# Second attention of a gated two-layer block: where the maxima, their transpose, the query halves and the values stand in a round

### What does this kernel compute?

```python
q = _heads(concat([ssm_states, hidden_states], -1) @ Wq, H)       # H = 32 heads of 16
k, v = _heads(hidden_states @ Wk, HK), _heads(hidden_states @ Wv, HK)   # HK = 8 groups
ssm_k, ssm_v = _heads(ssm_states @ Wsk, HK), _heads(ssm_states @ Wsv, HK)
kcat, vcat = concat([rep(ssm_k), rep(k)], 2), concat([rep(ssm_v), rep(v)], 2)
scores = einsum('bhqd,bhkd->bhqk', q, kcat) / sqrt(D) + bias
scores = where(mask, scores, -inf)              # a window of 64 keys back, in both halves
o = einsum('bhqk,bhkd->bhqd', softmax(scores), vcat)
x = x + tanh(g) * (o.reshape(B, T, HID) @ Wo)
```

### What was edited?

The loop has nine maxima instead of twelve; the other seven stand in the tail, three of them between `otr2` and `fc`. The transpose of the maxima, `mtr`, comes after `fc` and right before the second query half `q` 1, and the transposes of `xn` come last instead of before `fc`; so one buffer `xnT` does instead of two. The values stand four units behind the scores instead of two, with a ring of six buffers of probabilities instead of five.

```diff
-    PAIRS_G, UNITS, RING, LAG = GROUPS // 2, 16, 5, 2
+    PAIRS_G, UNITS, RING, LAG = GROUPS // 2, 16, 6, 4
...
-    xnT = [sb(f"w_xnT{i}", [P, KT, SEQ]) for i in range(2)]
+    xnT = sb("w_xnT", [P, KT, SEQ])
...
-    order = steps("gather", [0], 3) + merge(units(range(UNITS)) + steps("pv", [UNITS // 2 - 1], 0), maxima[:12]) \
-        + norm[:1] + steps("q", [0], 2) + maxima[12:13] + norm[1:2] + outs[:1] + maxima[13:14] + outs[1:] + norm[2:] \
-        + maxima[14:] + steps("kv", [0], 2) + steps("mtr", [0], 1) + steps("otr2", [0], 0) + steps("xn", [0], 3) \
-        + steps("fc", [0], 0) + steps("q", [1], 2)
+    order = steps("gather", [0], 3) + merge(units(range(UNITS)) + steps("pv", range(UNITS // 2 - 2, UNITS // 2), 0), maxima[:9]) \
+        + norm[:1] + steps("q", [0], 2) + maxima[9:10] + norm[1:2] + outs[:1] + maxima[10:11] + outs[1:] + norm[2:] \
+        + maxima[11:12] + steps("kv", [0], 2) + maxima[12:13] + steps("otr2", [0], 0) + maxima[13:] + steps("fc", [0], 0) \
+        + steps("mtr", [0], 1) + steps("q", [1], 2) + steps("xn", [0], 3)
```

More of the change, by code:

```diff
@@ L864, in step @@
                     act.wait_ge(full[jobs.slot(j)], jobs.before(b, j) + 1)
-                    nc.scalar.activation(xnT[par][:, :, :].rearrange("p k (t q) -> p t k q", t=BT),
+                    nc.scalar.activation(xnT[:, :, :].rearrange("p k (t q) -> p t k q", t=BT),
                                          banks(*j).rearrange("p t (k q) -> p t k q", k=KT), ACT.Copy).then_inc(done[jobs.slot(j)], 1)
@@ L933, in step @@
                         for k in range(QK):
-                            rhs = ctxT[:, k, :] if k < KT else xnT[par][:, k - KT, :]
+                            rhs = ctxT[:, k, :] if k < KT else xnT[:, k - KT, :]
                             op = nc.tensor.matmul(banks("q", n)[:, 0, e * SEQ:e * SEQ + SEQ], wq[:, k, 2 * n + e, :],
@@ L943, in step @@
                         for k in range(KT):
-                            for i, lhs in enumerate((ctxT, xnT[par])):
+                            for i, lhs in enumerate((ctxT, xnT)):
                                 nc.tensor.matmul(banks("kv", n)[i * KBLK:i * KBLK + KBLK, 1, kb * P:kb * P + P],
@@ L947, in step @@
                                                  start=(k == 0), stop=(k == KT - 1))
-                    for i, rhs in enumerate((ctxT, xnT[par])):
+                    for i, rhs in enumerate((ctxT, xnT)):
                         for k in range(KT):
```

### Where does the old version spend its time?

How to read it: one execution, slowest core, us unless ns; L and a number is a source line. 1 busy time by engine, 2 the same in 40 slices (tenths; PEclk the granted TensorE clock), 3 DMA queues, 4 the chain that set the end, 5 groups by cost and what they waited for, 6 DMA issues and landing times. The chain is left out here.

```text
span 1764.6 us, 23090 instructions
## 1 busy us (share of the span) xinstructions
PE 1400.6 (79%) x8945; PEld 918.1 (52%) x8966; DVE 863.7 (49%) x1319; ACT 681.6 (39%) x780; POOL 205.1 (12%) x178
## 2 busy tenths in 40 slices
PE   3488888888644999999467898999899883788975
PEld 3444444543444888888255566556566431333432
DVE  2455556554252344443315444444543514878873
ACT  1054554435312343433000422422331434787783
POOL 0000001000005222320120100100100001212200
PEclk8699999998855999999777999999999896889887
DMA  6332334421314544551362332342233104000000
GB/s 174 97 83 63 67 76 82 83 46 51 124 48 150 172 146 163 179 186 67 127 140 38 78 73 43 69 75 53 58 54 52 20 1 150 0 25 12 12 24 24
DMA packets 103309, 140.48 MB, mean 80 GB/s; under 512 B 63029, under 2 KB 67941, under 8 KB 99385
## 3 DMA queue, kind: packets, MB, share of 16 engines
q1 hardware_dynamic: 96938, 120.34, 26.3%
q0 software_dynamic: 5760, 18.88, 3.7%
q10 hardware_dynamic: 528, 0.09, 0.0%
HBM read 80.32 MB, written 23.07 MB: 59 GB/s over the span
## 5 line engine op out<-in xcount | busy, mean ns | idle before, releaser
L827 DVE TENSOR_REDUCE w_neg_max<-ps 128x4 f32<-128x1024 f32 x128 | 155.1, 1222 | 106.6 <-PE ps L973 106.4
L375 DVE TENSOR_REDUCE c_neg_max<-ps 128x4 f32<-128x1024 f32 x128 | 155.4, 1223 | 50.6 <-PE ps L509 50.0
L896 ACT ACTIVATE w_probs<-ps 128x1024 f32<-128x1024 f32 (+1 forms) x128 | 112.6, 919 | 87.9 <-PE ps L994 85.5
L447 ACT ACTIVATE c_probs<-ps 128x1024 f32<-128x1024 f32 x128 | 124.7, 1035 | 39.1 <-PE ps L527 39.0
L968 PE MATMUL ps<-w_kT,w_qT 50*128 50x256 f32 x512 | 71.7, 364 | 49.3 <-DVE w_neg_max L827 18.9
L509 PE MATMUL ps<-c_kT,c_qT 48*128 48x256 f32 x512 | 63.7, 338 | 54.9 <-DVE c_neg_max L375 39.1
L509 PEld LDWEIGHTS ps<-c_kT,c_qT 48*128 48x128 f32 x512 | 41.6, 201 | 106.1 <-DVE c_neg_max L375 52.4
L968 PEld LDWEIGHTS ps<-w_kT,w_qT 50*128 50x128 f32 x512 | 45.3, 208 | 81.4 <-issue 35.9
L873 ACT ACTIVATE w_q_hi<-ps 128x512 fp32r<-128x512 f32 x16 | 9.6, 598 | 179.9 <-PE ps L935 179.9
L1939 PE MATMUL ps<-f_w,f_xqT 128*128 128x512 bf16 x246 | 75.8, 460 | 1.5 <-issue 1.2
L538 PE MATMUL ps<-c_probs,c_v_tok 128*32 128x512 f32 x512 | 73.9, 652 | 2.3 <-ACT c_probs L447 2.3
(11 more groups left out here) (285 smaller groups left out, 2855.4 us busy)
## 6 DMA issues: line engine op xcount, KB each, us to landing
m_wgu<-in_m_wgu SPq DMA_DIRECT2D x8, 1408.0 KB, 6.1
y_d<-m_y SPq DMA_DIRECT2D x8, 1280.0 KB, 6.3
c_qT<-c_q_hi SPq DMA_DIRECT2D x64, 128.0 KB, 4.6
c_w_raw<-in_f_w SPq DMA_DIRECT2D x8, 1024.0 KB, 6.8
m_w_raw<-in_f_w SPq DMA_DIRECT2D x8, 1024.0 KB, 6.8
w_qT<-w_q_hi SPq DMA_DIRECT2D x256, 32.0 KB, 2.1
m_wd<-in_m_wd SPq DMA_DIRECT2D x8, 768.0 KB, 6.7
c_ctxT<-in_ctxT SPq DMA_DIRECT2D x8, 512.0 KB, 3.8
```

The source lines that it names most:

```text
L375: nc.vector.tensor_reduce(neg_max[:, t, :, 2 * ip:2 * ip + 2, gi], banks(*j).rearrange("p r (i k) -> p r i k", i=2), AX.X, ALU.max, negate ...
L447: nc.scalar.activation(probs[:, n % RING, :, :], banks(*j), ACT.Exp).then_inc(done[jobs.slot(j)], 1)
L827: nc.vector.tensor_reduce(neg_max[:, :, a, gi, qb:qb + 2], banks(*j)[:, :, 0:2 * COLS].rearrange("p r (e k) -> p r e k", e=2), AX.X, ALU.m ...
L896: nc.scalar.activation(probs[:, n % RING, :, 0:cols], banks(*j)[:, :, 0:cols], ACT.Exp).then_inc(done[jobs.slot(j)], 1)
```

### How fast was the old version?

| what | value |
|---|---|
| time, median of 3 runs | 1773.14 us (1762.97 to 1773.66) |
| profiled execution | 1766.38 us, span 1764.6 us |
| TensorE busy over the span | 1400.6 us, 79% |
| VectorE, ScalarE busy | 863.7 us (49%), 681.6 us (39%) |
| granted TensorE clock, mean | 0.894 |
| one round's loop, of a round in the middle | 1176 to 1204 us |
| second query half's last matmuls before it start | 1174.22 us, 1.89 us for eight |
| first query half's first matmul behind it | 1203.98 us |
| context load of that round, from issue to landing | 3.7 us |
| eight xn transposes; one maximum's matmuls | about 1.1 us; about 0.85 us |

### What happened to the run time?

Change in run time: -1.2%.

| | before | changed |
|---|---|---|
| median | 1768.06 us (4 runs, 1760.64 to 1773.66) | 1744.66 us (4 runs, 1740.88 to 1751.02) |
| profiled execution | 1766.38 us, span 1764.6 | 1745.37 us, span 1743.6 |
| second attention, from its first VectorE copy to its last update of x | 864.30 to 1455.51: 591.2 us | 863.78 to 1431.18: 567.4 us |
| seven rounds, from the first to the last ScalarE copy of transposed maxima | 967.75 to 1407.63: 439.9 us | 969.87 to 1390.76: 420.9 us |
| five rounds in the middle, from the second to the seventh such copy | 1029.77 to 1354.08: 324.3 us | 1034.50 to 1343.37: 308.9 us |

The ratio is 0.988, with a 95% interval of 0.984 to 0.992: 23 us less. A second set of runs gave 0.9912 (0.9881 to 0.9943). The whole of the difference lies in the second attention: it is 591.2 - 567.4 = 23.8 us shorter, the profiled executions as wholes 21.0.

What follows compares the result with a forecast made beforehand. TensorE was taken as the bound in the second attention's steady rounds, so only waits and lost clock could go: 11.3 + 10 + 5.5 - 6 = 21 us, from 1773 to 1752, stated as 1750 us; range 1738 to 1766.

Steps and rivals of the forecast that it cites:

- The main cause: Ninth maximum in the loop: TensorE's wait for the second query half's spreads goes, 11.3 us in six rounds.
- The clock's term: Behind the ninth maximum's wait: 1.7 us of granted clock lost per round, six times that, 10 us, won back.
- The settling of the query half: First maximum's wait for the query half's settling, 5.5 us, goes, covered by xn transposes that now follow the query half.
- The new wait for the context load: First query half, reached sooner in a 20 us loop, waits about 1 us for its context, 6 us in six rounds.
- Values four units behind: Value matmuls in the loop, four units behind the scores, meet no wait worth naming; no time counted.
- The rest of the order: Three maxima leave the loop, bringing the first query half sooner; no gain counted for this or the moved xn transposes.
- The transpose behind fc: Tail, before the second query half: the maxima's rows still have the query half and xn, 8 us, to land in.
- The wait ahead of the xn transposes: 6.7 us before the xn transposes goes, but as much may return at three maxima between otr2 and fc; counted nothing.
- The strongest way to the other side: SyncE's chain ends too late for first unit or query half: some 5 us a round, 1785 us; over 1% slower 0.06.

### Why was the prediction right in its time, and where its steps missed?

**The main cause held.** The prediction put the gain on the wait of the ninth maximum for the second query half's 24 spreads (11.3 us in six rounds) and on the clock behind it. In the changed kernel that wait is gone and the middle loop's clock is 1.00 instead of 0.94. This is shown by one swap in the kernel before, the second query half ahead of fc with twelve maxima left in the loop. It alone took the wait and the clock's drops away, by starting the spreads earlier, and the kernel went from 1763.5 to 1742.5 us, ratio 0.9891 (0.9845 to 0.9936), as the whole change has 0.988 (0.984 to 0.992). The second attention fell by 22.9 us there and by 23.8 with the change. 11.3 us is the wait itself and 7.6 us the slow stretches behind it, 18.9 together. The changed kernel comes to the same from the other side: its ninth maximum starts 20.1 to 21.7 us after the first instead of 17.4 to 18.3, when the spreads have landed.

**The clock's term was sized too large: 10 us, and the rows give 7.6.** The step took one round's loss, 1.7 us, times six. The kernel before shows a slow stretch behind the waits of 2.03, 2.27, 2.14 and 2.10 us and a clock of 1.00 behind those of 1.39 and 1.40 us: four rounds, not six. By the granted clock these four lose 3.4, 1.7, 1.7 and 3.4 us (11.10 us at 0.69 lose 3.4), which is 10.2: as a loss of clock the forecast's 10 is right by luck. But a slow stretch costs the time what its end is late, and that is 2.82, 0.90, 0.94 and 2.92 us. In the two shorter ones a wait of 0.39 us for a reduction, which the other rounds have, is hidden. With ten matmuls put into the wait the clock held in five of six rounds, but the time stayed (1765.4 against 1763.5 us), because the filling held the ninth maxima up by 4.5 of the 6.1 us that the clock gave back, and cost 4.45 us more ahead of the rounds: the second attention as a whole took 591.4 us against 591.2.
**The settling of the query half was not covered.** The prediction gave back 5.5 us because the transposes of xn now follow the query half. The wait only moved: 5.5 us before, 5.3 us after, now at the first scores. A round has 41 jobs in three slots of PSUM, and 41 is no multiple of three, so at the seam between rounds the order of slots breaks: the second query half is job 39 (from 0) of the changed kernel and has slot 0, and so has the next round's first score, only one job away. I had counted the slots on through the seam.

**The new wait for the context load did not come, and for a bad reason.** The prediction put the wait of the first query half for the next batch's context at 1 us a round, by a loop of 20 us. The changed loop takes 21.8 us, so the load, landed 20.2 us after the loop's start, is in time. With the values two units behind instead of four the loop is fast enough, and there the query half waits for it in three or four rounds, up to 1.5 us, 3.9 and 4.1 us in all.

**Values four units behind were called free; they cost the most of all that was missed.** With the distance put back to two units alone, the changed kernel took 1732.7 instead of 1744.7 us, and on one chip side by side 1730.6 instead of 1748.4 us (ratios to the kernel before 0.9794 and 0.9912, whose intervals do not touch). 9.6 to 11.5 us of that are in the second attention: 8 us in the seven rounds (412.5 and 413.1 us against 420.9 and 420.8), 1 in the last round, the rest ahead of the first. A maximum waits 0.83 us in each loop for the reduction before it, and scores wait for exponentials 11 times instead of 6. In both executions with four units the clock also drops once more, at about 1110 us, behind a score that waits 1.11 and 0.86 us for the exponential after ScalarE's table load. Both executions with two units have that wait at the same place, 1.12 us, and the clock holds; why it falls with four units stays open.

**The rest of the order was counted as nothing and was worth as much as the distance took.** The prediction named no gain from fewer maxima in the loop, and let the waits at the transposes of xn only move. With two units the changed order takes 33.5 and 35.3 us from the second attention, the swap alone 22.9. So 11 to 12 us come from the rest; in the seven rounds the waits for reductions went from 16.7 to 8.2 us. Which part of the order earns how much no run shows.

**The transpose behind fc was needed, and the prediction only said it would not hurt.** With the maxima moved but the transpose right behind the last of them, it waited 16.1 us in seven rounds for the last reduction and the clock fell in six of them; that kernel gained 6 us (ratio 0.9979, 0.9958 to 1.0001, so it may be nothing) instead of 23. The wait ahead of the xn transposes (4.8 us between 1020 and 1420 us), which I had counted as nothing, shrank to one of 2.0 us ahead of a maximum.

So the sum came near (21 us forecast, 23 measured) partly by luck, as errors stood against each other: the clock and the settling were counted too high by 2.4 and 5.3 us, the load's wait of 6 us did not come, and the 9.6 to 11.5 us that the distance took away met 11 to 12 us of the order that went uncounted. The strongest way to the other side, that SyncE's chain ends too late for the first scores, did not occur in the middle rounds; only the last round, which has no query half to cover it, waits 4.5 us for the maxima's rows.

### What carries over to other kernels?

Before moving work into a gap, look at what the waiting instruction needs and when that was started: here starting the 17 us of DMA issues one dense job earlier alone was worth as much as the whole change. Price each part of a change by itself: this one held a part that cost 10 us or more in the second attention beside parts worth 33 or more. And count ring slots through the seam of a round, where the number of jobs is no multiple of the slots.

### What did the runs show of the hardware?

- SyncE took 17.0 us for the 24 issues of 32 KB spreads in the kernel before, 0.71 us each, and 16.7 us in the changed one. So this chain of small DMAs was bound by its issuing engine: a spread landed 2.1 us behind its issue (median). The Trainium skill, "DMA: Bandwidth & Descriptors", section "Anatomy of one DMA — SWDGE (gpsimd) path", puts the sequencer's dispatch at some 50 ns for the GpSimd path; the rows here, of SyncE's queue, show 0.71 us from one issue to the next.
- Among these short matmuls the granted clock fell behind all four waits of 2.03 to 2.27 us for the spreads and behind neither of 1.4 us. The length of the wait does not decide it alone: with the maxima moved and the transpose right behind them the clock stayed at 1.00 behind a wait of 2.19 us, and in the changed kernel it fell behind one of 1.11 us. With the wait filled by matmuls it fell in one round of six.
